# Splitting the attention inputs and weights into rounded halves, on one core

### Which function is being tuned?

```python
qkv = x @ w_qkv.T + b_qkv                      # q, k, v
scores = einsum('bhqd,bhkd->bhqk', q, k) / sqrt(hd) + sliding_mask(S)
ctx = einsum('bhqk,bhkd->bhqd', softmax(scores), v)
x = layernorm(x + ctx @ w_out.T + b_out)
W1 = einsum('k,kir,kro->io', w1, fc1_A, fc1_B)  # w1, w2: softmax of the logits
W2 = einsum('k,kir,kro->io', w2, fc2_A, fc2_B)
x = layernorm(x + gelu(x @ W1) @ W2)
```

### What was edited?

From batch 3 on the queries and keys, and from batch 2 on the values, are no longer one product of float32 but three products of fp32r halves (high by high, high by low, low by high), added up in PSUM. ACT rounds x and the weights to the high halves, POOL subtracts these from the originals to get the low ones; all of that stands in the slots b = 0 and b = 1. SyncE loads the transposed x of a batch after every second chunk rather than every fourth.

```diff
+X_SPLIT = [3, 2, 4, 5, 6, 7]
...
+        xTh = sb("xTh", [P, B, XW], F32R)
+        xTl = sb("xTl", [P, B, XW], F32R)
+        wqkh = sb("wqkh", [P, 2, D], F32R)
...
             for c in range(3, 2 * CH):
                 load_chunk(c)
-                if c % 4 == 0 and c // 4 + 2 < B:
-                    load_xT(c // 4 + 2)
+                if c % 2 == 0 and 3 <= c // 2 + 1 < B:
+                    load_xT(c // 2 + 1)
...
# TensorE, project(b)
+                if b >= 3:
+                    pe.wait_ge(w_low, 1)
+                    pe.wait_ge(x_low, X_SPLIT.index(b) + 1)
+                    xh, xl = xTh[:, b, HALO:HALO + S], xTl[:, b, HALO:HALO + S]
+                    for n, o in enumerate((q_ps(b), k_ps(b))):
+                        pe.matmul(o, wqkh[:, n, :], xh, start=True, stop=False)
+                        pe.matmul(o, wqkh[:, n, :], xl, start=False, stop=False)
+                        pe.matmul(o, wqkl[:, n, :], xh, start=False, stop=True).then_inc(qk_ready, 1)
+                    return
...
# TensorE, values(b)
-                pe.matmul(windows(ps[:, 5, :], V_STEP, KW + WIN, KW), wvT, windows(xT[:, b, :], 2 * QB, QB, KW),
-                          start=True, stop=True).then_inc(v_ready, 1)
...
+                if b >= 2:
+                    pe.wait_ge(w_low, 2)
+                    pe.wait_ge(x_low, X_SPLIT.index(b) + 1)
+                    pe.matmul(v, wvh[:, :], keys(xTh), start=True, stop=False)
+                    pe.matmul(v, wvh[:, :], keys(xTl), start=False, stop=False)
+                    pe.matmul(v, wvl[:, :], keys(xTh), start=False, stop=True).then_inc(v_ready, 1)
+                else:
+                    pe.matmul(v, wvT, keys(xT), start=True, stop=True).then_inc(v_ready, 1)
...
# ScalarE
+            def round_x(b):
+                act.wait_ge(xT_loaded[b], 16)
+                act.wait_ge(xT_cleared, 2)
+                act.activation(xTh[:, b, :], xT[:, b, :], ACT.Copy).then_inc(x_high, 1)
...
             for b in range(-1, B - 1):
+                if b == 1:
+                    round_x(2)
+                    round_x(4)
                 if b + 2 < B:
                     place_q(b + 2)
                     place_k(b + 2)
+                if b == 0:
+                    act.wait_ge(wqk_loaded, 16)
+                    act.wait_ge(v_masks_loaded, 16)
+                    act.activation(wqkh[:, :, :], wqkT[:, :, :], ACT.Copy).then_inc(w_high, 1)
+                    round_x(3)
+                    act.activation(wvh[:, :], wvT, ACT.Copy).then_inc(w_high, 1)
+                if b == 1:
+                    round_x(5)
                 exponentials(b + 1, 0)
...
+                if b == 1:
+                    round_x(6)
+                    round_x(7)
                 if b >= 0:
                     place_v(b + 1)
...
# GpSimd
+            def split_x(b):
+                pool.wait_ge(x_high, X_SPLIT.index(b) + 1)
+                pool.tensor_tensor(xTl[:, b, :], xT[:, b, :], xTh[:, b, :], ALU.subtract).then_inc(x_low, 1)
...
             for b in range(B):
                 if b + 1 < B:
                     bias_x(b + 1)
+                if b == 1:
+                    split_x(2)
+                    split_x(4)
                 for i in (2 * b + 4, 2 * b + 5):
                     if i < PAIRS:
                         scale_pair(i)
+                if b == 0:
+                    pool.wait_ge(w_high, 1)
+                    pool.tensor_tensor(wqkl[:, :, :], wqkT[:, :, :], wqkh[:, :, :], ALU.subtract).then_inc(w_low, 1)
+                    split_x(3)
+                    pool.wait_ge(w_high, 2)
+                    pool.tensor_tensor(wvl[:, :], wvT, wvh[:, :], ALU.subtract).then_inc(w_low, 1)
+                if b == 1:
+                    split_x(5)
                 for k, c in enumerate(split):
                     if c // 4 == b + 2:
                         split_chunk(k)
+                if b == 1:
+                    split_x(6)
+                    split_x(7)
                 if b >= 1:
                     normalise_z(b - 1)
```

More of the change, by code:

```diff
@@ L89, in block_kernel @@
         xT = sb("xT", [P, B, XW])
+        xTh = sb("xTh", [P, B, XW], F32R)
+        xTl = sb("xTl", [P, B, XW], F32R)
+        wqkh = sb("wqkh", [P, 2, D], F32R)
+        wqkl = sb("wqkl", [P, 2, D], F32R)
+        wvh = sb("wvh", [P, D], F32R)
+        wvl = sb("wvl", [P, D], F32R)
         qx = sb("qx", [P, BLOCKS, NQ, QB])
@@ L226, in block_kernel @@
         x1T_split = sem("x1T_split")
+        x_high = sem("x_high")
+        x_low = sem("x_low")
+        w_high = sem("w_high")
+        w_low = sem("w_low")
         wide_high = sem("wide_high")
@@ L342, in values, with keys @@
                     pe.wait_ge(v_turned, b)
-                pe.matmul(windows(ps[:, 5, :], V_STEP, KW + WIN, KW), wvT, windows(xT[:, b, :], 2 * QB, QB, KW),
-                          start=True, stop=True).then_inc(v_ready, 1)
+                v = windows(ps[:, 5, :], V_STEP, KW + WIN, KW)
+                def keys(x):
+                    return windows(x[:, b, :], 2 * QB, QB, KW)
+                if b >= 2:
[6 more added lines that the diff above has]
+                    pe.matmul(v, wvT, keys(xT), start=True, stop=True).then_inc(v_ready, 1)
             def scores(b):
```

### What did one profiled run look like?

How to read it: one execution, slowest core, us unless ns; L and a number is a source line. 1 busy time by engine, 2 the same in 40 slices (tenths; PEclk the granted TensorE clock), 3 DMA queues, 4 the chain that set the end, 5 groups by cost and what they waited for, 6 DMA issues and landing times.

```text
span 109.0 us, 4059 instructions
## 1 busy us (share of the span) xinstructions
PE 102.8 (94%) x1674; PEld 77.5 (71%) x1674; DVE 84.7 (78%) x199; ACT 75.7 (69%) x144; POOL 62.2 (57%) x102
## 2 busy tenths in 40 slices
PE   5999999999999999999999999999899999999940
PEld 2567583776668679488588777678678999898930
DVE  3295989947997999999999899999667267547281
ACT  3169959747699989989989989547992270805350
POOL 8772245242299789868959959920625720300980
PEclk9999999999999999999999999999999999999997
DMA  2899999887897888982000000000000001220033
GB/s 66 260 304 342 329 231 329 236 295 265 233 301 228 280 277 254 291 278 83 0 6 0 0 6 6 0 6 0 0 6 0 0 3 40 62 69 27 0 96 96
DMA packets 10673, 14.46 MB, mean 133 GB/s; under 512 B 1056, under 2 KB 6560, under 8 KB 10656
## 3 DMA queue, kind: packets, MB, share of 16 engines
q1 hardware_dynamic: 10096, 13.75, 40.1%
q10 hardware_dynamic: 560, 0.46, 1.4%
HBM read 13.16 MB, written 1.05 MB: 130 GB/s over the span
## 4 chain that ended last, share of the span: by engine, by line
PE 70%; DVE 12%; POOL 6%; issue 6%; ACT 3%; POOLq 1%
PE ps L429 15%; PE ps L447 10%; PE ps L363 9%; PE ps L387 5%; PE ps L398 4%; PE ps L344 4%; PE ps L458 3%; PE ps L334 3%; ACT vx L576 2%; DVE top L718 2%; PE ps L333 2%; PE ps L441 2%; PE ps L442 2%; PE ps L440 2%; PE ps L453 2%
## 5 line engine op out<-in xcount | busy, mean ns | idle before, releaser
L576 ACT ACTIVATE vx<-v_sb 32x512 f32<-32x512 f32 x32 | 21.3, 665 | 1.5 <-DVE v_sb L681 0.8
L429 PE MATMUL ps<-parts 128*128 128x512 f32 x44 | 21.7, 608 | 0.0
L718 DVE TENSOR_REDUCE top<-ps 128x16 f32<-128x768 f32 x16 | 15.1, 944 | 4.2 <-PE ps L363 4.1
L583 ACT ACTIVATE pr<-pr 128x768 f32<-128x768 f32 x16 | 13.5, 852 | 5.3 <-DVE pr L720 5.3
L887 POOL TENSOR_TENSOR widl<-parts,widh 128x512 fp32r<-128x512 f32 x10 | 12.8, 1284 | 6.0 <-ACT widh L591 6.0
L880 POOL TENSOR_TENSOR parts<-parts,wcol 128x256 f32<-128x256 f32 x16 | 9.7, 614 | 11.5 <-DMA parts<-in_weights 10.5
L563 ACT ACTIVATE qx<-ps,bqm,small_sb 128x256 f32<-128x256 f32 x28 | 13.5, 563 | 3.7 <-PE ps L363 3.6
L720 DVE TENSOR_TENSOR pr<-ps,top 128x768 f32<-128x768 f32 x16 | 15.3, 958 | 0.5
L363 PEld LDWEIGHTS ps<-kx,qx 32*128 32x128 f32 x512 | 15.4, 187 | 0.0
L603 ACT ACTIVATE hT<-ps 128x512 f32<-128x512 f32 x16 | 8.9, 601 | 9.2 <-PE ps L442 7.2
L726 DVE STREAM_TRANSPOSE pT<-pr 128x768 f32<-128x768 f32 x16 | 15.0, 944 | 0.4 <-ACT pr L583 0.4
(11 more groups left out here) (98 smaller groups left out, 185.3 us busy)
## 6 DMA issues: line engine op xcount, KB each, us to landing
parts<-in_weights SPq DMA_DIRECT2D x32, 320.0 KB, 4.1
xr<-in_x SPq DMA_DIRECT2D x8, 128.0 KB, 3.9
xT<-in_x_t SPq DMA_DIRECT2D x7, 128.0 KB, 4.4
out<-yo SPq DMA_DIRECT2D x3, 256.0 KB, 2.3
v_masks_sb<-in_v_masks SPq DMA_DIRECT2D x1, 200.0 KB, 3.7
late_sb<-in_late ACTq DMA_DIRECT2D x1, 192.0 KB, 3.6
wqkT<-in_w_qk_t SPq DMA_DIRECT2D x1, 128.0 KB, 3.2
xT<-in_x_t ACTq DMA_DIRECT2D x1, 128.0 KB, 3.4
```

Of the source, the lines that this page charges most:

```text
L429: mm = pe.matmul(w_ps, parts[:, c % RING, 0:D], parts[:, c % RING, D:], start=start, stop=stop, skip_group_check=True)
L576: act.activation(vx[r, b % 2, :, :, :, u, 0:HD].rearrange("p i w j d -> p (i w) j d"), v_sb[r, :, :].rearrange("p m (j d) -> p m j d", j=N ...
L583: act.activation(p, p, ACT.Exp).then_inc(exp_done, 1)
L718: dve.tensor_reduce(t3, s4, AX.X, ALU.max).then_inc(max_found, 1)
```

### How long did it take before?

| | before |
|---|---|
| median of 3 runs (lowest to highest) | 111.12 us (110.97 to 113.72) |
| profiled execution: time | 110.87 us |
| profiled execution: span of the trace | 109.0 us |
| mean granted TensorE clock | 0.994 |

### What was expected?

The prediction took TensorE to bound the kernel from about 10 to 55 us. It summed 111.1 us before + 3.1 us of standstill - 1.0 us from shorter products = 113.2 us, with a range of 111.6 to 114.8 us.

### What happened to the run time?

The kernel now needs 5.2% more time.

The changed kernel takes 118.16 us (median of 4 runs, 116.46 to 118.42), before 111.22 us: a ratio of 1.0521 with a 95% interval of [1.0448, 1.0594]. It is slower by 5%. The ratio compares fast runs alone (117.93 and 116.46 us of the changed kernel); the two others, at 118.38 and 118.42 us, count as slow, though at the granted clock of 0.956 that the first has too. The profiled execution took 117.93 us with a span of 116.1 us, 7.1 us more than before.

The account below looks back on a forecast made before the run.

Parts of the forecast that it names:

- The standstill: Slot 0, before the projection of batch 3: TensorE waits for low halves from GpSimd until 25.4 us, adding 3.1 us.
- the two extra loads ahead of the chunk: Two more x loads of 131 KB go ahead of chunk 11, an estimated 0.9 us at about 280 GB/s.
- The clock: TensorE after the wait for low halves: a lower granted clock would add to the time; no size was given.
- The gain of the products: TensorE: ten query and key and six values products give back at most 1.4 us; 1.0 us counted.
- The later halves come in time: Halves after those for batch 3: GpSimd and ScalarE have gaps to make them; no cost was counted.
- The strongest way to the other side: No slowdown: x loads do not delay chunk 11, wait only 2.2 us, products gain 1.4 us or more: 111.7 us.

### Why the prediction failed

The main cause of the 5% is one wait and what it did to the clock. TensorE stood still for 3.5 us ahead of the projection of batch 3, because GpSimd made the low halves only behind a scaling that was held up by its load; within this standstill TensorE's clock fell to one half, and 9.3 us of work then ran at half speed. With the low halves made first the kernel took 112.91 us instead of 118.16 us (1.0133 times the kernel before, instead of 1.0521). With the wait alone put into the old kernel, and no query, key or value product split, it took 119.38 us. The prediction was 113.2 us, with 114.8 us as its upper end.

**The standstill: right.** It was forecast that TensorE would reach the projection at 22.2 us and get the halves at 25.4 us, 3.1 us later. It started at 25.41 us, 3.18 us later than before; as TensorE had come there a little sooner, at 21.9 us, it stood still for 3.51 us. The two parts of that were near too: the subtractions took 0.68 and 0.72 us (forecast 0.65 and 0.69), and the scaling came 0.74 us later (forecast 0.9 for the two extra loads ahead of the chunk; with the new order of the loads alone it came 0.55 us later).

**The clock: the step that failed.** The prediction said that "a lower granted clock after the standstill would add to it", and counted nothing for it in the sum, the range or a rival. It was the largest term. The granted clock was 1.00 until about 24.5 us, 0.50 to about 34.75 us, and 1.00 after that. With the same products and the clock kept at 1.00, the stretch from the projection to the scores of batch 3 took 9.54 us instead of 13.91 us: the half clock cost 4.4 us. The milestones agree. The delay against the kernel before was 3.2 us at the projection, 7.4 us at the scores of batch 3 and 7.1 us at the end: the wait brought 3.2 us, the half clock, less what the shorter products gave back, 4.2 us, and 0.3 us came back later. The Trainium skill, in "TensorE: Matmul & The Clock Gate", section "Terms", puts the penalty at the throttled time times the share of clock lost. By that the 9.3 us of work at half clock come to an estimated 4.7 us; the trace agrees nearly, with 4.4 us. The same page, section "What's actually happening", states: "the default state is throttled, and activity releases the throttle"; the trace agrees in that the clock fell while TensorE did nothing and came back after uninterrupted work.

That it was the standstill and not the new products is shown by a run. With 15 unused float32 products in the wait, TensorE got to the projection no sooner (25.66 us), but the clock stayed at 1.00, the time from the scores of batch 2 to those of batch 3 fell from 12.36 to 8.64 us, and the kernel took 115.68 us instead of 118.16 us. With a wait of 0.49 us instead of 3.51 us the mean clock of the whole execution was 0.997.

**The gain of the products: over-sized.** A gain of 1.0 us, at most 1.4 us, was counted, since the products get shorter. They did: 0.12 us for each 256 columns and 0.17 us for each 384 columns, so 0.35 us for 0.43 and 0.51 us for 0.65, which is 1.6 us over all of them. But little of it came through: about 0.3 us in the slot behind the projection (8.64 us at full clock, with the wait filled, against 8.93 us before), and 0.3 us from there to the end of the changed kernel, whose chain ran mostly on VectorE from 41 to 59 us. With the wait gone, going back to float32 products changed nothing that can be measured: ratio to before 1.0106 [1.0064, 1.0149] with them, 1.0133 [1.0078, 1.0188] with the split ones.

**"The later halves come in time": only half right.** No product waited for a later half, but the work of making them cost time: with the float32 products and all roundings and subtractions kept, and no long wait, the kernel stayed 1.1% above before. ScalarE and GpSimd had gaps in the old trace, yet each works in the order written. In the kernel with the low halves first, ScalarE waited 2.3 us for the scaling of chunks 14 and 15 and then still had roundings to do; TensorE waited 1.1 us for keys, and the two slots from 32 to 53 us took 10.95 and 10.11 us instead of 8.82 and 9.02 us. The loads in their new order are not the reason by themselves: alone they gave 0.9995 [0.9946, 1.0044]. Whether the roundings or the subtractions weigh more stays open; the chain of waits there passes through two roundings (0.64 us) between the late scaling and the keys.

**The strongest way to the other side** (a wait of 2.2 us and the full gain of the products, 111.7 us) fell at both ends: the loads did delay the chunk, and the gain did not come through even with no wait.

### What carries over to other kernels?

A wait put into a TensorE that had none may have to be priced twice: once for the wait, and once for the work behind it at half clock. Here a wait of 3.5 us cost 3.2 us and 4.4 us, and one of 0.49 us left the clock as it was. Look first at where in its engine's program the new producer stands: the same three subtractions, moved ahead of an instruction that waits for a load, gave back 5.2 us by the medians. And a gap in an engine that works in order is not free time when later work on it is needed soon: 1.1% was lost to roundings and subtractions put into gaps of ScalarE and GpSimd, and shorter products on TensorE could not be seen behind it.

### What did the runs show of the hardware that was not expected?

TensorE worked for 9.3 us without a gap at a granted clock of 0.50, after a standstill of 3.5 us, before the clock was back at 1.00. The length of the half-clock stretch differs from run to run: another run of the changed kernel had a mean granted clock of 0.970 instead of 0.956 and took 116.46 instead of 117.93 us. By these means and the spans (114.5 and 116.1 us) its stretch is an estimated 6.9 us long, against 10.2 us. Fifteen float32 products whose result nobody used kept the clock at 1.00 through the same wait.
